# TensorE takes POOL's chunks first and fourth in all four big stages

**Profiler page.** How to read it: one execution, slowest core, us unless ns; L and a number is a source line. 1 busy time by engine, 2 the same in 40 slices (tenths; PEclk the granted TensorE clock), 3 DMA queues, 4 the chain that set the end, 5 groups by cost and what they waited for, 6 DMA issues and landing times.

```text
span 1023.3 us, 16373 instructions
## 1 busy us (share of the span) xinstructions
PE 1016.5 (99%) x4740; PEld 338.9 (33%) x4740; DVE 925.2 (90%) x520; ACT 738.8 (72%) x1244; POOL 890.8 (87%) x229
## 2 busy tenths in 40 slices
PE   9999999999999999999999999999999999999998
PEld 3333333333333333333333333333333333333332
DVE  5898998999989999899988989899898998999986
ACT  1767867777777767777687686786777767777772
POOL 5998979799797997978979799897989979799695
PEclk9999999999999999999999999999999999999999
DMA  9999396594947939389484985929769196792500
GB/s 252 260 249 252 90 235 141 138 212 113 234 115 168 224 94 233 91 194 220 98 189 110 216 199 121 235 51 225 177 149 241 43 225 151 172 212 67 122 0 9
DMA packets 70688, 166.94 MB, mean 163 GB/s; under 512 B 29280, under 2 KB 29536, under 8 KB 70624
## 3 DMA queue, kind: packets, MB, share of 16 engines
q1 hardware_dynamic: 68800, 162.13, 68.2%
q10 hardware_dynamic: 1824, 4.20, 1.5%
HBM read 164.69 MB, written 9.96 MB: 171 GB/s over the span
## 4 chain that ended last, share of the span: by engine, by line
PE 96%; DMA 2%; SPq 1%; POOL 0%; issue 0%; DVE 0%; ACT 0%; POOLq 0%
PE acc L764 69%; PE last_two L764 27%; DMA x0rot<-x_twice 2%; PE acc L796 1%; POOL zp L412 0%; DMA x_twice<-xt 0%; SPq L253 0%; SPq L275 0%; SPq L288 0%; SPq L246 0%; DVE sums L457 0%; ACT act_sb L592 0%; DVE rows L463 0%; PE xk L796 0%; PE last_two L796 0%
## 5 line engine op out<-in xcount | busy, mean ns | idle before, releaser
L412 POOL TENSOR_TENSOR zp<-x0rot,half 128x2048 f32<-128x2048 f32 x192 | 871.5, 4575 | 116.7 <-ACT half L607 106.8
L493 DVE TENSOR_TENSOR zv<-x0rot,xk 128x2048 f32<-128x2048 f32 x316 | 709.6, 2279 | 75.9 <-ACT xk L607 50.4
L764 PE MATMUL acc<-zv,w_sb 128*64 128x512 f32 x2160 | 565.6, 592 | 0.8 <-POOL zp L412 0.4
L764 PE MATMUL acc<-zp,w_sb 128*64 128x512 f32 x1152 | 354.0, 593 | 0.0
L607 ACT COPY half<-act_sb 32x512 f32<-32x512 f32 x504 | 310.6, 616 | 9.5 <-issue 2.4
L764 PEld LDWEIGHTS acc<-zv,w_sb 128*64 128x64 f32 x2160 | 180.1, 137 | 364.6 <-issue 343.9
L607 ACT COPY xk<-act_sb 32x512 f32<-32x512 f32 x504 | 292.6, 581 | 6.4
L764 PE MATMUL last_two<-zv,w_sb 128*64 128x512 f32 x880 | 227.5, 593 | 0.2
L493 DVE TENSOR_TENSOR zv<-x0rot,last_two 128x2048 f32<-128x2048 f32 x64 | 145.8, 2279 | 0.0
L764 PEld LDWEIGHTS acc<-zp,w_sb 128*64 128x64 f32 x1152 | 107.3, 137 | 110.6 <-issue 105.3
L592 ACT ACTIVATE act_sb<-acc 128x512 f32<-128x512 f32 x58 | 34.7, 598 | 133.7 <-PE acc L764 105.4
(11 more groups left out here) (39 smaller groups left out, 105.4 us busy)
## 6 DMA issues: line engine op xcount, KB each, us to landing
x0rot<-x_twice SPq DMA_DIRECT2D x374, 256.0 KB, 8.0
x0rot<-x_twice SPq DMA_DIRECT2D x250, 128.0 KB, 8.4
x0rep<-xt SPq DMA_DIRECT2D x124, 128.0 KB, 2.7
x_twice<-xt SPq DMA_DIRECT2D x64, 128.0 KB, 10.5
xj<-xt SPq DMA_DIRECT2D x60, 64.0 KB, 3.5
x0rot<-x_twice ACTq DMA_DIRECT2D x10, 256.0 KB, 11.3
out<-rows SPq DMA_DIRECT2D x124, 12.0 KB, 7.2
w_sb<-w SPq DMA_DIRECT2D x2, 512.0 KB, 16.5
```

Source lines behind the costliest of these rows:

```text
L412: i = nc.gpsimd.tensor_tensor(zp[:, z % NZP].rearrange("p a c -> p (a c)").rearrange("p (a c) -> p a c", a=na), x0rot[:, slot, a0:a0 + na, ...
L493: i = nc.vector.tensor_tensor(zv[:, z % NZV].rearrange("p a c -> p (a c)").rearrange("p (a c) -> p a c", a=na), x0rot[:, slot, a:a + na, c ...
L764: last = [nc.tensor.matmul(out[K * blk:K * blk + K, :], lhsT, rhs[blk], start=first, stop=end) for blk in range(2)]
```

**Old kernel.**

- median of 3 runs: 1024.69 us (1023.83 to 1024.84)
- profiled execution: 1025.17 us, span 1023.3 us
- VectorE (DVE) busy: 925.2 us (90%)
- ScalarE (ACT) busy: 738.8 us (72%)
- POOL busy: 890.8 us (87%)
- granted TensorE clock: 1.00 of full speed

**Reference program.**

```python
xk = x0
for W in (W0, W1, W2):          # 32 x 32 x 64, then 32 x 64 x 64 twice
    xk = relu(einsum('bmd,bhd,mhk->bkd', x0, xk, W))
    outs.append(sum(xk, axis=2))
y = concatenate(outs, axis=1)   # 2048 x 192
```

**Modification.** From period 1 on all four big stages take the order that stages 1 and 3 had: POOL's first chunk first and its second chunk fourth. That alters stages 4 and 5; period 0, the small stages and the contents of each chunk stay.

```diff
-PE_ORDER_BEHIND0 = [("g", 0), ("v", 0), ("v", 1), ("g", 1), ("v", 2), ("v", 3), ("both", 4)]
+PE_ORDER_POOL_FIRST = [("g", 0), ("v", 0), ("v", 1), ("g", 1), ("v", 2), ("v", 3), ("both", 4)]
 PE_ORDER0 = [("v", 0), ("v", 1)]
...
-                order = PE_ORDER_BEHIND0 if k in (1, 3) and w.tc > 0 else PE_ORDER if layer else PE_ORDER0
+                order = PE_ORDER0 if layer == 0 else PE_ORDER_POOL_FIRST if w.tc > 0 else PE_ORDER
```

**Outcome.**

| | before | after |
|---|---|---|
| median of 15 runs | 1024.48 us (1023.06 to 1025.56) | 1022.45 us (1021.95 to 1024.21) |
| profiled execution | 1025.17 us, span 1023.3 us | 1021.97 us, span 1020.2 us |

The account below looks back on a forecast made before the run. The prediction took TensorE to bound the kernel, busy 1016.5 of 1023.3 us. Seven late starts of stage 4 at 0.23 us, about 1.6 us, were to turn 1024.69 into about 1023.1 us, between 1021.2 and 1025.2.

Parts of the forecast that it names:

- only lost slots can be won: TensorE's stream: busy 1016.5 of 1023.3 us; chunk order alters no matmul's number or size, so only idle slots count.
- The wait of 0.91 us at the start of stage 4: Odd periods 3 to 15: stage 4's weights wait for VectorE's first chunk; 7 x 0.23, about 1.6 us to win.
- POOL is early enough: Stage 4, odd periods: POOL's first chunk, finished at about 225.0 us, is 2.3 us early if taken first.
- later release of VectorE's buffers: Stages 4 and 5: VectorE's first and third chunks given back 1.72 us later; in stage 4 still early enough.
- most likely no more than 0.2% of change: Whole kernel: chance 0.61 for within 0.2%, 0.27 for faster by over 0.2%, 0.12 for slower.
- The 1029 us that a hold-up would have given: Stage 5: later release or POOL's first chunk costs some 0.4 us in each of 15 periods; slower had chance 0.12.

**Why the prediction was right.**

The main cause of the measured outcome is one late start in every odd period from period 3 on. TensorE was ready for stage 4, VectorE's first chunk was not, and about 0.24 us of its stream were lost each time (0.11 us in the last); POOL's chunk had been ready for over 2 us and now fills the place. Two periods, measured from one joint product of layer 0 to the next, fell from 125.07 to 124.82 us. With the new order in stage 4 alone they take the same 124.82 us, with it in stage 5 alone they stay at 125.07 us.

Point by point:

- *TensorE bounds the kernel, and only lost slots can be won.* So it was: TensorE is busy 99% of the span before and after, with the same 4740 matmul records. The busy share can't show the loss, as a matmul's shown 0.59 us reaches over the 0.43 us to the next start; the starts show it. The Trainium skill, page Perfetto Trace Analysis, section "Tensor Engine Instruction (MATMUL, LD_WEIGHTS)", says that the profiler estimates the end of a TensorE instruction and doesn't observe it. The trace is in line with that: in period 3 of the kernel before, the last matmul of stage 3 starts at 226.94 and is shown until 227.53, the first of stage 4 starts at 227.56, 0.62 us after it instead of 0.43. Of these 0.19 us only 0.03 us appear as idle time.
- *The wait of 0.91 us at the start of stage 4 costs 0.2 to 0.25 us, in about seven periods, about 1.6 us in all.* Measured: 0.24 us in each of six (1.45 us over the six). In the last odd period the wait was 0.77 us, and three pairs of matmuls took 1.40 us there (976.89 to 978.29, by their weight loads) instead of 3 x 0.43, or 1.29 us, so it cost 0.11. The sum is 1.45 plus 0.11, about 1.6 us. At 0.23 us each, this last one was counted at twice its cost, and the six a hair too low; that the sum came out at 1.6 us all the same is in part luck.
- *POOL is early enough, and later release of VectorE's buffers holds nothing up.* POOL's chunk was 2.3 us early as forecast. VectorE's following three chunks took 6.67 us before and after, and with stage 5 alone changed the distance of two periods did not grow. The 1029 us that a hold-up would have given did not come.
- *The time.* Forecast were 1023.1 us and most likely no more than 0.2% of change; measured were 1022.45 us, 2.03 us less by the medians and 0.17%, or 1.7 us, less by the ratio (interval 0.10% to 0.24%, 1.0 to 2.5 us). The traces account for about 1.6 us. The remaining 0.1 to 0.4 us lie inside the interval, and what they are stays open. The start of the program moves by more than that from one profile to another: in six profiles the first joint product came between 65.10 and 67.09 us, although all six kernels take their chunks in the same order up to there. In the profile before, four weight loads between 27.78 and 35.71 us waited 0.49 to 1.24 us for VectorE, in the profile after one, for 0.60 us at 34.02. So of the 3.1 us between the two profiled spans only about half is the change.

What the forecast did not say is that the two moves in stage 4 need each other. With POOL's first chunk put first and its second left fifth, stage 4 starts on time, VectorE's third chunk is then too late by more, and two periods take 124.91 us. With the second chunk moved alone they take 125.07 us. The moves bring 0.16 and 0 us each alone, and 0.25 us together.

**What to carry to other kernels.**

When the bounding engine takes chunks from two producers, let it begin each stage with the chunk that is ready first by the trace, and see which later chunk becomes late once the stage starts on time. Price a wait by the starts of the bounding engine on both sides of it, not by its length: a weight load here has a lead of 0.43 us over its matmul, which absorbs part of the lateness. A gain of 0.2% is hard to settle by time when runs of one kernel spread over 2.5 us; a distance inside the steady part of the trace, here repeating to 0.01 us, settles it.

**What the runs showed of the hardware.**

A weight load that comes late costs less than its wait. In steady state loads start 0.43 us ahead of their own matmul (225.34 and 225.77 at the start of stage 4 after the change), with 0.29 us of idle time between them. Three pairs of matmuls take 1.29 us where nothing is late, by the starts of their loads. In the kernel before they took 1.29 us too around a wait of 0.50 us, 1.40 around one of 0.77 us and 1.54 around one of 0.91 us. With only POOL's first chunk moved they took 1.38 us around a wait of 0.75 us, and in the last odd period 1.29 us (980.28 to 981.57) around one of 0.60 us. So waits of 0.50 and 0.60 us cost nothing, and those of 0.75, 0.77 and 0.91 us cost 0.09, 0.11 and 0.25 us. Taking the usual 0.29 us off, lateness of 0.21 and 0.31 us was free, and of 0.46 to 0.62 us all but about 0.37 us was lost time. All these are loads of 128x64 float32 weights for matmuls of 128x512; no other shape was measured.

The Trainium skill, page TensorE: Matmul & The Clock Gate, section "Step-by-step: what each phase is for", says that weights of the next tile load while the matmul of this one runs, as the engine pulls weight loads ahead. The trace agrees: the load at 225.34 us starts together with the last matmul of the stage before it.
